# The MLP's layer norm of x1 made in the mixer, one batch later, and stored as rows

## The diff under test

The norm of x1 moves from the MLP into the mixer. While batch b is in the mixer, VectorE makes the moments of x1 of batch b-1 in steps 1 and 2, the seed and the refinement of its inverse root ride on those of the second norm of batch b+1 (tiles twice as wide, two GpSimd operations more), ScalarE writes the normalised rows over x1 in steps 6 and 7, and two DMAs store them. The MLP's VectorE no longer touches x1 for the norm: a DMA loads the normalised rows of the next batch as soon as the present ones are transposed. The rows of batch 0 are loaded before the mixer's last batch; the last batch is normalised by VectorE at the head of the MLP.

```diff
@@ mixer, SyncE
+            def store_n1(b, t):
+                sp.dma_start(scratch["n1"][bass.ds(b, 1), t * P:(t + 2) * P, :].rearrange("a (t p) d -> p (a t) d", p=P),
+                             x1[:, t:t + 2, :]).then_inc(n1_out.sem, 16)
...
+                    if n > 5 and not (isinstance(b, int) and b == 0):
+                        sp.wait_ge(n1_sb.sem, n1_sb.at(b - 1, 2 * n - 10))
+                        store_n1(b - 1, 2 * n - 12)
...
+            sp.wait_ge(xT_mm.sem, 2 * NB)
+            sp.wait_ge(n1_out.sem, n1_out.at(NB - 2, 0))
+            sp.dma_start(nrm[:], scratch["n1"][0, :, :].rearrange("(t p) d -> p t d", p=P)).then_inc(n1_in.sem, 16)
             body(NB - 1, False)
-            sp.wait_ge(x1_out.sem, 16 * NB)
@@ mixer, ScalarE
+            def normalize_x1(b, tiles):
+
+                done = (NB, NEWTON) if isinstance(b, int) and b == NB - 2 else (b + 2, 2 * NEWTON)
+                act.wait_ge(s_rstd.sem, s_rstd.at(done[0], done[1] + SHIFT))
+                act.wait_ge(x1_out.sem, x1_out.at(b + 1, 0))
+                for t in tiles:
+                    act.activation(x1[:, t, :], x1[:, t, :], ACT.Identity, bias=off[:, t:t + 1],
+                                   scale=rs[:, TT + t:TT + t + 1]).then_inc(n1_sb.sem, 1)
...
+                    if s in (6, 7) and not (isinstance(b, int) and b == 0):
+                        normalize_x1(b - 1, (2 * s - 12, 2 * s - 11))
@@ mixer, VectorE
+        def x1_stats(dve, b):
+            dve.wait_ge(x1_sb.sem, x1_sb.at(b + 1, 0))
+            for t in range(TT):
+                dve.bn_stats(stats[:, TT + t, :], x1[:, t, :]).then_inc(x1_moments.sem, 1)
+
+        def x1_mean(dve, b):
+            wait_alone(dve, x1_moments.sem, x1_moments.at(b, 4), dve_passed)
+            for t in range(TT):
+                dve.bn_aggr(mv[:, TT + t, :], stats[:, TT + t, :]).then_inc(x1_moments.sem, 1)
...
+                    if not first:
+                        if s == 1:
+                            x1_stats(dve, b - 1)
+                        if s == 2:
+                            x1_mean(dve, b - 1)
                     if not last:
                         for part in NORMS.get(s, ()):
                             layer_norms(dve, b + 1, part)
+                    elif s == 3:
+                        aggregate(dve, NB, 1)
@@ mixer, GpSimd
-                pool.wait_ge(s_seed.sem, s_seed.at(b, SEED * (half + 1)))
-                refine_inverse_root(pool, s_rstd, b, NEWTON * half, ve[:], rs[:], nt[:], pool_passed)
+                done = 0 if isinstance(b, int) and b == NB else half
+                pool.wait_ge(s_seed.sem, s_seed.at(b, SEED * (done + 1)))
+                cols = columns_of(b, half)
+                refine_inverse_root(pool, s_rstd, b, NEWTON * done, ve[:, cols], rs[:, cols], nt[:, cols], pool_passed)
+                if cols.stop > TT:
+                    n = NEWTON * (done + 1)
+                    pool.tensor_tensor(off[:], mv[:, TT:, 0], rs[:, TT:], ALU.mult).then_inc(s_rstd.sem, 1)
+                    wait_alone(pool, s_rstd.sem, s_rstd.at(b, n + 1), pool_passed)
+                    pool.tensor_scalar(off[:], off[:], -1.0, None, ALU.mult).then_inc(s_rstd.sem, 1)
...
-                pool.wait_ge(x1_out.sem, x1_out.at(b, 0))
+                pool.wait_ge(n1_out.sem, n1_out.at(b, 0))
@@ mlp, SyncE
+                if behind == 1:
+                    sp.wait_ge(last_norm.sem, TT)
+                    for t in (0, 2):
+                        sp.dma_start(rows_of(scratch["n1"], NB - 1)[:, t:t + 2, :], x1[:, t:t + 2, :]
+                                     ).then_inc(n1_out.sem, 16)
+                    sp.wait_ge(n1_out.sem, n1_out.at(NB, 0))
                 if not last:
-                    sp.wait_ge(s_norm.sem, s_norm.at(b + 1, 0))
-                    load_x1(b + 1)
+                    sp.wait_ge(xT_mm.sem, xT_mm.at(b, 2))
+                    sp.dma_start(nrm[:], rows_of(scratch["n1"], b + 1)).then_inc(n1_in.sem, 16)
...
-            load_x1(0)
+            sp.wait_ge(x1_out.sem, 16 * NB)
@@ mlp, TensorE
-                        pe.wait_ge(s_norm.sem, s_norm.at(b, 4))
+                        pe.wait_ge(n1_in.sem, n1_in.at(b + 1, 0))
                         pe.wait_ge(hid_f.sem, hid_f.at(b, 0))
@@ mlp, VectorE
             def body(b, behind, last):
-                if not last:
-                    moments_x1(b + 1)
+                if behind == 0:
+                    last_x1()
                 if behind >= 3:
                     place(b - 3)
                 if behind >= 1:
                     moments_x2(b - 1)
-                if behind >= 1 or not last:
-                    deviations(b + 1, None if last else b + 1, b - 1 if behind >= 1 else None)
-                if not last:
-                    norm_x1(b + 1)
+                    dve.wait_ge(s_h2.sem, s_h2.at(b - 1, 0))
+                    deviations(b)
...
-            moments_x1(0)
-            deviations(0, 0, None)
-            norm_x1(0)
```

More of the change, by code:

```diff
@@ L47 @@
 SCALE = DH ** -0.5
-SEED, NEWTON = 3, 12
+SEED, NEWTON, SHIFT = 3, 12, 2
 ROOT = 13
@@ L166, in __init__ @@
         self.v_in = m.counter("v_in")
-        self.tanh_c = m.counter("tanh_c")
-        self.silu_c = m.counter("silu_c")
+        self.c_made = m.counter("c_made")
         self.mod_mm = m.counter("mod_mm")
@@ L174, in __init__ @@
         self.low = m.counter("low")
-        self.low_late = m.counter("low_late")
         self.grouped = m.counter("grouped")
@@ L243, in tanh @@
         act.wait_ge(self.c_in.sem, 16)
-        act.activation(self.th[:], self.cT[:], ACT.Tanh, scale=0.5).then_inc(self.tanh_c.sem, 1)
+        act.activation(self.th[:], self.cT[:], ACT.Tanh, scale=0.5).then_inc(self.c_made.sem, 1)
     def high_part(self, act, j):
@@ L259, in modulation @@
     def modulation(self, pe):
-        pe.wait_ge(self.silu_c.sem, 2)
+        pe.wait_ge(self.c_made.sem, 3)
         for n in range(3):
@@ L268, in silu @@
     def silu(self, dve):
-        dve.wait_ge(self.tanh_c.sem, 1)
+        dve.wait_ge(self.c_made.sem, 1)
         dve.scalar_tensor_tensor(out=self.sc[:], in0=self.th[:], scalar=1.0, in1=self.cT[:], op0=ALU.add,
-                                 op1=ALU.mult).then_inc(self.silu_c.sem, 1)
-        dve.wait_ge(self.silu_c.sem, 1)
-        dve.tensor_scalar(self.sc[:], self.sc[:], 0.5, None, ALU.mult).then_inc(self.silu_c.sem, 1)
+                                 op1=ALU.mult).then_inc(self.c_made.sem, 1)
+        dve.wait_ge(self.c_made.sem, 2)
+        dve.tensor_scalar(self.sc[:], self.sc[:], 0.5, None, ALU.mult).then_inc(self.c_made.sem, 1)
     def copy_modulation(self, dve, n):
@@ L395, in blanks, with mixer @@
                   channel_multiplier=0).then_inc(self.blanked.sem, 1)
-def mixer(nc, din, w, scratch, out, NB):
+def mixer(nc, din, w, keep, scratch, out, NB):
     with ExitStack() as ctx:
@@ L406, in mixer @@
         shsc = m.sb("shsc", [P, 2, D])
-        nrm = m.sb("nrm", [P, TT, D])
+        nrm, x1 = keep["nrm"], keep["x1"]
         h = m.sb("h", [P, TT, D])
         hres = m.sb("hres", [P, TT, D])
[L410 to L414, removed]
+        stats = m.sb("stats", [P, 2 * TT, 6])
+        mv = m.sb("mv", [P, 2 * TT, 2])
+        ve = m.sb("ve", [P, 2 * TT])
+        rs = m.sb("rs", [P, 2 * TT])
+        nt = m.sb("nt", [P, 2 * TT])
+        off = m.sb("off", [P, TT])
         xTf = m.sb("xTf", [P, KD, L])
@@ L431, in mixer @@
         mix = m.sb("mix", [P, TT, D])
-        x1 = m.sb("x1", [P, TT, D])
         sc = m.ps("sc", [P, 4, 512])
@@ L447, in mixer @@
         dve_passed, pool_passed = m.counter("dve_passed"), m.counter("pool_passed")
-        s_stats = m.counter("s_stats", 8)
-        s_aggr = m.counter("s_aggr", 8)
+        s_moments = m.counter("s_moments", 16)
+        x1_moments = m.counter("x1_moments", 8)
+        n1_sb = m.counter("n1_sb", TT)
+        n1_out, x1_out, n1_in = keep["n1_out"], keep["x1_out"], keep["n1_in"]
         s_seed = m.counter("s_seed", 2 * SEED)
-        s_rstd = m.counter("s_rstd", 2 * NEWTON)
+        s_rstd = m.counter("s_rstd", 2 * NEWTON + SHIFT)
         s_norm0 = m.counter("s_norm0", 4)
@@ L490, in mixer @@
         x1_sb = m.counter("x1_sb", TT)
-        x1_out = m.counter("x1_out", 16)
         gate_out = m.counter("gate_out", 16 * TT)
         h_first = m.counter("h_first")
-        root_first = m.counter("root_first")
         start = Startup(nc, ctx, din, w, scratch, out, NB * L, [pm[:], pv[:], sc[:, 3, :]])
@@ L857, in moments, with columns_of @@
             for t in tiles:
-                dve.bn_stats(stats[:, t, :], src[:, t, :]).then_inc(s_stats.sem, 1)
+                dve.bn_stats(stats[:, t, :], src[:, t, :]).then_inc(s_moments.sem, 1)
+        def columns_of(b, half):
+            return slice(TT if isinstance(b, int) and b == NB else 0,
+                         2 * TT if half == 1 and not (isinstance(b, int) and b < 2) else TT)
         def aggregate(dve, b, half):
```

(105 more changed lines are left out.)

## The computation

```python
h = _layernorm(x, axis=-1) * (1 + ca) + sa
# attention + state-space mixer
x1 = h + g * attn + (1.0 - g) * y_ssm
# MLP
hn = _layernorm(x1, ln2_g, ln2_b)
x1 = x1 + gelu(hn @ mlp_W1 + mlp_b1) @ mlp_W2 + mlp_b2
x = x + ga * x1
# two of eight experts for each token
x = x + gb * ffn(_layernorm(x, axis=-1) * (1 + cb) + sb)
```

## Baseline

| | before |
|---|---|
| time, median of 3 runs (us) | 2008.95 (2008.63 to 2011.93) |
| profiled execution: time, span (us) | 2012.55, 2010.8 |
| TensorE, VectorE, ScalarE, GpSimd busy (share of the span) | 88%, 72%, 48%, 53% |

### Its profile

The page is one execution under the profiler, slowest core; times in us unless marked ns, Lnnn a source line. Parts: engine busy times, 40 slices in busy tenths (PEclk is TensorE's granted clock), DMA queues, the critical chain, the costliest instruction groups (busy, mean ns, idle before and its releaser), DMA issues. The chain is left out here.

```text
span 2010.8 us, 65948 instructions
## 1 busy us (share of the span) xinstructions
PE 1771.6 (88%) x23596; PEld 1382.0 (69%) x23597; DVE 1438.2 (72%) x3305; ACT 974.9 (48%) x1750; POOL 1066.1 (53%) x1262
## 2 busy tenths in 40 slices
PE   3899999999999999698888988806999999999997
PEld 1666777777777777465565665605888888888886
DVE  5877878878878886498888888732666666666665
ACT  2344444444444444355545545304565655556564
POOL 5333334433333333257767677643666666666664
PEclk6999999999999999799988988857999999999998
DMA  4222222222222211244524434303554445454453
GB/s 147 65 70 72 71 71 60 60 62 66 64 63 62 64 53 45 87 142 137 151 93 136 130 110 138 92 11 92 95 95 89 89 92 92 93 91 88 91 94 56
DMA packets 157181, 174.94 MB, mean 87 GB/s; under 512 B 36676, under 2 KB 137735, under 8 KB 156864
## 3 DMA queue, kind: packets, MB, share of 16 engines
q1 hardware_dynamic: 102784, 96.91, 16.9%
q0 software_dynamic: 36352, 56.78, 15.1%
q10 hardware_dynamic: 17856, 18.37, 2.6%
HBM read 109.40 MB, written 53.99 MB: 81 GB/s over the span
## 5 line engine op out<-in xcount | busy, mean ns | idle before, releaser
L1924 POOL DMA_INDIRECT out<-experts_y,experts_entry x144 | 235.6, 1636 | 190.4 <-DVE experts_y L1900 163.3
L1865 DVE TENSOR_SCALAR experts_v<-experts_v 128x512 f32<-128x512 f32 x144 | 74.2, 516 | 219.8 <-ACT experts_v L1839 215.0
L828 ACT ACTIVATE mixer_prob<-mixer_sc 128x1024 f32<-128x1024 f32 x128 | 131.1, 1024 | 182.6 <-PE mixer_sc L682 182.6
L1839 ACT ACTIVATE experts_g<-experts_pg,x_b 128x256 f32<-128x256 f32 x288 | 120.7, 470 | 181.9 <-PE experts_pv L131 180.7
L1914 POOL DMA_INDIRECT experts_rows<-scratch_xs,experts_entry x144 | 172.7, 1199 | 59.2 <-issue 42.7
L937 DVE TENSOR_REDUCE w_mx<-mixer_sc 128x8 bf16<-128x1024 f32 x128 | 156.5, 1222 | 28.4 <-PE mixer_sc L656 28.4
L129 PE MATMUL experts_pg<-experts_xT,x_w 128*128 128x256 f16 x576 | 158.1, 275 | 11.4 <-issue 7.6
L1539 POOL DMA_INDIRECT scratch_queue<-mlp_entry,mlp_slot x128 | 133.7, 1044 | 51.0 <-issue 38.5
L129 PE MATMUL experts_py<-x_w,experts_hh 128*128 x576 | 157.8, 274 | 2.0 <-DVE experts_hl L1877 2.0
L131 PE MATMUL experts_py<-x_w,experts_hl 128*128 x576 | 157.8, 274 | 0.0
L130 PE MATMUL experts_py<-x_w,experts_hh 128*128 x576 | 157.8, 274 | 0.0
(11 more groups left out here) (372 smaller groups left out, 5769.4 us busy)
## 6 DMA issues: line engine op xcount, KB each, us to landing
mixer_x<-in_x SPq DMA_DIRECT2D x64, 128.0 KB, 2.9
w_Kz<-mixer_Kt SPq DMA_DIRECT2D x64, 128.0 KB, 2.6
mixer_hres<-mixer_h SPq DMA_DIRECT2D x16, 512.0 KB, 4.3
scratch_xs<-scratch_mod SPq DMA_DIRECT2D x64, 128.0 KB, 3.5
scratch_x<-mixer_x SPq DMA_DIRECT2D x16, 512.0 KB, 2.9
mlp_xa<-scratch_x SPq DMA_DIRECT2D x16, 512.0 KB, 4.2
mlp_stage<-in_x_w SPq DMA_DIRECT2D x16, 512.0 KB, 4.2
mlp_xb<-scratch_x SPq DMA_DIRECT2D x16, 512.0 KB
```

The source lines that it names most:

```text
L828: act.activation(prob[:, n % 2, :].rearrange("p (c j) -> p c j", c=2), sc[:, 2:4, :], ACT.Exp, scale=SCALE).then_inc(exped.sem, 1)
L1839: act.activation(dst[:, q, f * ROWS:(f + 1) * ROWS], bank[:, q, f * ROWS:(f + 1) * ROWS], fn, bias=x["b1"][:, bass.ds(e, 1), bias + 2 * q ...
L1865: dve.tensor_scalar(v[:, q, :], v[:, q, :], -8.0, 10.0, ALU.max, ALU.min).then_inc(v_cut.sem, 1)
L1924: pool.indirect_dma_start(out=out, out_offset=bass.IndirectOffsetOnAxis(ap=entry[:, s, t, 0:1].bitcast(I32), axis=0), in_=y[:, s % 2, t, : ...
```

## A guess before measuring

The prediction took TensorE to set the MLP's time, with one wait a batch for VectorE's rows. Wait 40, clock 7 and MLP start 9, less mixer 12, gave 44 us faster: 1965 us, range 1940 to 1990.

## Timing with the edit

Run time went down by 2.7%.

The kernel after the change takes 1955.47 us (median, 1954.28 to 1956.55), the kernel before 2009.84 us on the same chip: 0.9727 of it, 95% interval 0.9711 to 0.9742, so 54.4 us faster. The forecast was 1965 us, 1940 to 1990.

What follows compares the result with a forecast made beforehand.

Steps and rivals of the forecast that it cites:

- The step that TensorE alone sets the time: In the MLP, TensorE was said to set the time, standing still once a batch for VectorE's rows, 49.0 us in 13 waits.
- The clock, forecast at 7 us: MLP output matmuls after the wait run at 0.42 us, later 0.27 us; without the stall, 0.5 us a batch back.
- The wait, forecast at 40 us: MLP transposes waiting about 3.8 us a batch for normalised rows: 14 batches at about 2.9 us won.
- The 0.9 us for the last gelu: Part of each MLP wait said to stay, about 0.9 us, since transposes also wait for the batch's last gelu.
- VectorE should not become the limit: In the MLP VectorE loses some 3.2 us of work a batch and was not expected to set the time.
- The start of the MLP, forecast at 9 us: TensorE's 16.14 us wait for the MLP's first rows loses about 9 us: load, moments, root and norm go.
- The mixer, forecast at 12 us: Cost of the norm's work in the mixer: 0.8 us a batch on TensorE over 15 batches, 12 us.
- the mixer's chain with 4 us a batch more: Mixer's maximum-to-exponential chain slowed by GpSimd and ScalarE additions, MLP wait moving to low halves: about 2030 us; slower 0.06.

## Looking back

### Why the prediction was right, and which of its terms were off

**The main cause.** The prediction said that the MLP's transposes stand still once a batch for VectorE's normalised rows and that loading them a batch ahead removes this. That is what happened: the 49.0 us of waits are gone, and first to last transposes of the MLP take 376.9 us instead of 431.6 us, 54.7 us less, which is as much as the whole kernel gained (54.4 us). With VectorE's dropped work put back into the MLP for nobody, while TensorE still took the loaded rows, 33.9 us of the 54.7 stayed. So the larger part comes with the rows' early arrival, and 20.8 us with VectorE's lighter load.

**The step that TensorE alone sets the time: not so.** On it the prediction counted about 2.9 us of each wait as won, 40 us. But with 30 idle matmuls put into the wait of the kernel before, the rows came as late as ever (3.44 us of matmuls and 0.87 us of wait, where the wait was 4.15 us), and first to last transposes still fell from 431.6 to 408.2 us, 23.4 us less, at a clock of 1.00. With the rows loaded early and VectorE's work kept they took 397.7 us, only 10.5 us less than that. Taken in this order the 54.7 us are 23.4 us for the clock, some 10.5 us for the wait itself and 20.8 us for VectorE's lighter load; another order might divide them otherwise. So the wait was the right place to look, and most of what it cost was the slow matmuls behind it.

**The clock, forecast at 7 us, measured at 21 us: the term that was mis-sized most.** The prediction saw that the output matmuls after the wait ran at 0.42 us and later at 0.27 us, and priced only those. Matmuls of the same kind that lasted 0.42 us started 0.21 us apart, those of 0.27 us 0.11 us apart, for 256 columns each: TensorE's two levels, 1.2 and 2.4 GHz. It overlooked that the eight transposes (1.96 us before, 1.09 us after) and the sixteen transposes of rows behind them (1.91 us, and 1.06 us where the wait was filled) ran at the lower level as well. TensorE's timeline before the change, with the sixteen transposes first:

```profile
1009.86 1.91 PE L1245 MATMUL mlp_pt<-w_identh,mlp_rows 128*128 128x128 f16 x16
1011.78 0.42 PE L130 MATMUL mlp_po<-w_w_lo,mlp_hidh 128*128 128x256 f16 x1
1011.99 0.42 PE L131 MATMUL mlp_po<-w_w_hi,mlp_hidl 128*128 128x256 f16 x1
...
1013.12 0.27 PE L131 MATMUL mlp_po<-w_w_hi,mlp_hidl 128*128 128x256 f16 x1
1013.23 0.27 PE L129 MATMUL mlp_po<-w_w_hi,mlp_hidh 128*128 128x256 f16 x1
```

Over 13 batches TensorE's busy time fell by 21.1 us for the same matmuls, at a granted clock of 0.91 before and 1.00 after. The run that shows it as a cause left VectorE's work and the rows' lateness as they were: with the 30 idle matmuls in the wait of the kernel before, the clock stayed at 1.00 and the kernel took 1983.68 us against 2010.57 us. Its first to last transposes give the clock 23.4 us, near the 21.1 us; busy time alone is a rough measure, as it was 329.7 us, also at 1.00, in the run with VectorE's work put back. The Trainium skill ("TensorE: Matmul & The Clock Gate", "What's actually happening") says that a gate passes half or all of the clock pulses, by how busy the engine has lately been. The trace agrees as to the two levels, with 0.21 and 0.11 us from one such matmul to the next. The sum of idle time alone does not tell the clock: 53.7 us of it over 13 batches, most of it in one wait of about 4 us a batch, went with a clock of 0.91, and 34.3 us in shorter pieces (the longest 1.4 us), in the run with VectorE's work put back, with a clock of 1.00.

**The wait, forecast at 40 us, measured at 31 us.** This is TensorE's idle time, which over 13 batches fell from 53.7 to 22.8 us; what its fall was worth is told above. The 0.9 us for the last gelu was foreseen (12.9 us in 15 waits). Not foreseen were 11.6 us of new waits in the hidden products: ScalarE's store of x2 stands ahead of a gelu and waits for GpSimd's last tile of x2, which is not ready in time. With that store issued two gelus later, that wait vanished, but TensorE waited 7.4 us for VectorE instead, and the time was not told apart from the changed kernel's (1953.62 and 1955.47 us).

**"VectorE should not become the limit" was right of the changed kernel and missed what it was worth.** VectorE is busy for 89% of the MLP's steady stretch after the change (303.78 of 343 us). But the prediction gave its 3.2 us less a batch no term of its own, as if only TensorE set the time. Before, the batch was a loop of both: TensorE waited for VectorE's rows, and VectorE waited 27.7 us in 13 batches for output products that TensorE made at the slow clock; with the idle matmuls in the wait that fell to 3.3 us. With the dropped work put back into the changed kernel it is busy for 94% and the batch is longer by 20.8 us over the MLP.

**The start of the MLP, forecast at 9 us, measured at 13 us.** From the mixer's last transposition of maxima to the first transposes of the MLP 25.9 us became 12.8 us: the first rows lie in memory before the MLP begins, so the load, moments, root and norm are gone from there.

**The mixer, forecast at 12 us, measured at 16 us (12 to 16 us over further profiles), and in another place.** The prediction spread 0.8 us over 15 batches, by GpSimd's longer root ahead of the low halves. The loop paid 0.34 us a batch, 5.1 us (2.0 to 5.1 us over further profiles of the same mixers). The other 11.1 us fall on the last batch alone, where three weight splits of 8.3 us on GpSimd came to stand behind the new root and held up a low half that VectorE waited 8.64 us for before it could write its next attention tile. With these splits ahead of the first batch the kernel took 1946.52 us, and the last batch 22.3 us instead of 32.7 us. With the whole norm left out of the mixer, and as many stores made, it took 1942.31 us: the stores cost next to nothing.

**Why the sum came close.** The four terms, 40 + 7 + 9 - 12 = 44 us, measured 31 + 21 + 13 - 16 = 49 us; the rest of the 56.0 us between the two profiled executions is 4.4 us after the last transposes of the MLP and some 3 us of the MLP's first batches, outside the stretch measured. What made the end 4.4 us shorter was not pursued. That the total was near is luck: a wait that was put too high and a clock that was put too low offset one another, and the 20.8 us that hang on VectorE's lighter load had no term of their own. The way in which it might have been slower (the mixer's chain with 4 us a batch more) did not come: a batch paid 0.34 us at most.

### What to carry to other kernels

When TensorE waits in one piece once a batch, look at the matmuls behind the wait as well: if the same matmul lasts longer there, the wait costs twice, and both transposes and products pay. Here the slow matmuls cost more (23.4 us) than the wait itself (some 10 us), because the engine that waits for the products set the pace. Price the clock from all the matmuls that run slow, and price the load taken off the engine that comes next in load (87% busy here), since it sets the pace next. When work is inserted into an in-order stream, look also at what stands behind it in the first and last turns of a loop: here one batch out of sixteen paid at least twice as much as the other fifteen together.

### What the runs showed of the hardware

One small VectorE instruction became longer where GpSimd's work now falls on it. The shift of the inverse root, 128x4 values, took 242 ns on average in the MLP before (in its form of eight values a row) and 886 ns after, as VectorE's groups by line of 860 to 1255 us before and 860 to 1203 us after show:

```profile
L114 DVE TENSOR_SCALAR mlp_rs<-mlp_ve 128x8 int32<-128x8 int32 x14 | 3.4, 242 | 0.5
```

```profile
L114 DVE TENSOR_SCALAR mlp_rs<-mlp_ve 128x4 int32<-128x4 int32 x14 | 12.4, 886 | 0.5
```

Ten of the fourteen shifts after the change lasted 1.17 or 1.18 us. Each of them began within 0.02 us behind the start of a GpSimd subtraction, which takes 1.16 us, and ended some 0.03 us behind its end: one ran from 1016.65 to 1017.83 us, the subtraction to 1017.80 us. Of the other four, three began 0.08 us ahead of a subtraction and one together with it; they took 0.17 us. With the store of x2 issued later the subtractions fall elsewhere, and the shift takes 180 ns on average. The Trainium skill ("SBUF — State Buffer", "SBUF: two separate sides") says that VectorE and GpSimd share a pair of ports under a lock that one instruction holds for its whole length, when VectorE's runs in a two-port mode or has two inputs in SBUF. The trace agrees as to the lock: each long shift ends with the subtraction that began ahead of it. That the shift runs in such a mode is not shown by any row.
